# Attention and per-unit MLP in one software pipeline: the order of the steps within a double step, and where a group's rarer steps stand

## The diff under test

On every engine the sequence of a step is put in another order, and the places (k) of the rare steps in a group change with it. On ACT an even step was exponentials 0, projection, rare steps, exponentials 1; it becomes inner unit, exponentials 0, projection, exponentials 1, and all other rare steps stand in odd steps. On DVE both row maxima stand ahead of the copy of the turned probabilities. On PE the inner unit of an even step stands right behind the scores. The turn of the next context moves from k=5 to k=1, that of the next queries from k=9 to k=11, the MLP's input from 6 and 7 to 7 and 9, and its inner units from 8 to 15 to 10 to 17, so that the last two, the sums and the output reach into the next group. No arithmetic is added or removed.

```diff
@@ -305,13 +305,13 @@
                 job["val", M] = len(job)
             if 0 <= K + 2 * AHEAD < NJ:
                 job["proj", K + 2 * AHEAD] = len(job)
-            if k == 6 and 0 <= g - 1 < NG:
+            if k == 1 and 0 <= g + 1 < NG:
+                job["ctx", g + 1] = len(job)
+            if k == 7 and 0 <= g - 1 < NG:
                 job["mlp_x", g - 1] = len(job)
-            if k == 7 and 0 <= g - 1 < NG:
+            if k == 9 and 0 <= g - 1 < NG:
                 job["mlp_s", g - 1] = len(job)
-            if k == 5 and 0 <= g + 1 < NG:
-                job["ctx", g + 1] = len(job)
-            if k == 9 and 0 <= g + 1 < NG:
+            if k == 11 and 0 <= g + 1 < NG:
                 job["query", g + 1] = len(job)
             if K % 2 and 0 <= M - 1 < NS:
                 job["out", M - 1] = len(job)
@@ -324,6 +324,9 @@
 
         def ring(kind, n):
             return RING[bank_of(kind, n)]
+
+        def unit_of_mlp(g, k):
+            return (g - 1, k - 10) if k >= 10 else (g - 2, k + 6) if k < 2 else (-1, 0)
 
         def place_of(M):
             return M // NM, M % NM // G, M % G
@@ -642,25 +645,29 @@
                 pool.wait_ge(res_ready.sem, res_ready.at(g - 1))
                 gp.tensor_tensor(x3b, x3, row(f_last[:, :]), ALU.add).then_inc(x3b_ready.sem, 1)
 
+            def prepare(g, n):
+                if n < 8:
+                    fetch(g, n)
+                elif n == 8:
+                    combine(g, 0)
+                elif n == 9:
+                    combine(g, 1)
+                elif n == 12:
+                    rsqrt(2, g)
+
             for K in range(-NK, NJ + NK):
                 g, k = K // NK, K % NK
-                f, n = (K + 3) // NK, (K + 3) % NK
-                if 1 <= f + 1 < NG:
-                    if n < 8:
-                        fetch(f + 1, n)
-                    elif n == 8:
-                        combine(f + 1, 0)
-                    elif n == 9:
-                        combine(f + 1, 1)
-                    elif n == 10:
-                        rsqrt(2, f + 1)
+                f, n = (K + 4) // NK, (K + 4) % NK
+                if k == 4 and 0 <= g - 1 < NG:
+                    rsqrt(3, g - 1)
+                if K % 2 == 0 and 1 <= f + 1 < NG:
+                    prepare(f + 1, n)
                 if 0 <= K < NJ:
                     scale_probs(K)
-                if 0 <= g - 1 < NG:
-                    if k == 3:
-                        rsqrt(3, g - 1)
-                    elif k == 4:
-                        add_last(g - 1)
+                if K % 2 == 1 and 1 <= f + 1 < NG:
+                    prepare(f + 1, n)
+                if k == 15 and 0 <= g - 1 < NG:
+                    add_last(g - 1)
 
         @block.scalar
         def _(act):
@@ -970,32 +977,39 @@
                 act.wait_ge(fd_done.sem, fd_done.at(g, 2))
                 sc.activation(fg, MACC[:, :], ACT.Copy).then_inc(fg_ready.sem, 1)
 
-            for K in range(-NK, NJ + NK + 1):
+            for K in range(-NK, NJ + NK + 8):
                 M, g, k = K // 2, K // NK, K % NK
-                if 0 <= g - 2 < NG and k == 0:
-                    mlp_sums(g - 2)
-                if K % 2 == 0 and 0 <= M < NS:
-                    exponentials(M, 0)
-                if 0 <= K + 2 * AHEAD < NJ:
-                    projected(K + 2 * AHEAD)
-                if 0 <= g - 1 < NG:
-                    if k == 5:
-                        normalise3(g - 1)
-                    elif k == 6:
-                        mlp_high(g - 1)
-                    elif k == 7:
-                        scale_high(g - 1)
-                    elif k >= 8:
-                        mlp_inner(g - 1, k - 8)
-                if 0 <= g + 1 < NG:
-                    if k == 5:
-                        context_high(g + 1)
-                    elif k == 8:
-                        normalise2(g + 1)
-                    elif k == 9:
-                        query_high(g + 1)
-                if K % 2 == 0 and 0 <= M < NS:
-                    exponentials(M, 1)
+                u, c = unit_of_mlp(g, k)
+                if K % 2 == 0:
+                    if 0 <= u < NG:
+                        mlp_inner(u, c)
+                    if 0 <= M < NS:
+                        exponentials(M, 0)
+                    if 0 <= K + 2 * AHEAD < NJ:
+                        projected(K + 2 * AHEAD)
+                    if 0 <= M < NS:
+                        exponentials(M, 1)
+                else:
+                    if 0 <= K + 2 * AHEAD < NJ:
+                        projected(K + 2 * AHEAD)
+                    if 0 <= u < NG:
+                        mlp_inner(u, c)
+                    if 0 <= g - 2 < NG and k == 5:
+                        mlp_sums(g - 2)
+                    if 0 <= g - 1 < NG:
+                        if k == 5:
+                            normalise3(g - 1)
+                        elif k == 7:
+                            mlp_high(g - 1)
+                        elif k == 9:
+                            scale_high(g - 1)
+                    if 0 <= g + 1 < NG:
+                        if k == 1:
+                            context_high(g + 1)
+                        elif k == 9:
+                            normalise2(g + 1)
+                        elif k == 11:
+                            query_high(g + 1)
 
 
         @block.vector
@@ -1424,41 +1438,39 @@
                 dve.wait_ge(stored.sem, stored.at(g - 1))
                 v.tensor_tensor(flat(res), MACC[:, :], flat(x3b), ALU.add).then_inc(res_ready.sem, 1)
 
-            for K in range(-NK, NJ + NK + 3):
+            for K in range(-NK, NJ + NK + 14):
                 M, g, k = K // 2, K // NK, K % NK
                 if K % 2 == 0:
                     if 0 <= M < NS:
                         row_max(M, 0)
+                        row_max(M, 1)
                     if 0 <= M - 1 < NS:
                         turned_probs(M - 1, 0)
                     if 0 <= M < NS:
-                        row_max(M, 1)
                         row_scale(M, 0)
                 else:
                     if 0 <= M - 1 < NS:
                         turned_probs(M - 1, 1)
                     if 0 <= M < NS:
                         values(M)
-                if 0 <= g - 2 < NG and k == 2:
-                    result(g - 2)
-                if 0 <= g - 1 < NG:
-                    if k == 3:
-                        residual3(g - 1)
-                        moments3(g - 1)
-                    elif k == 6:
-                        mlp_low(g - 1)
-                    elif k == 7:
-                        scale_low(g - 1)
-                if 0 <= g + 1 < NG:
-                    if k == 5:
-                        context_low(g + 1)
-                    elif k == 7 and g + 1 > 0:
-                        moments2(g + 1)
-                    elif k == 9:
-                        query_low(g + 1)
-                if K % 2:
-                    if 0 <= M < NS:
                         row_scale(M, 1)
+                    if 0 <= g - 1 < NG:
+                        if k == 3:
+                            residual3(g - 1)
+                            moments3(g - 1)
+                        elif k == 7:
+                            mlp_low(g - 1)
+                        elif k == 9:
+                            scale_low(g - 1)
+                    if 0 <= g + 1 < NG:
+                        if k == 1:
+                            context_low(g + 1)
+                        elif k == 7 and g + 1 > 0:
+                            moments2(g + 1)
+                        elif k == 11:
+                            query_low(g + 1)
+                    if 0 <= g - 2 < NG and k == 13:
+                        result(g - 2)
                     if 0 <= M - 1 < NS:
                         head_rows1(M - 1)
 
@@ -1799,11 +1811,14 @@
                                      start=(M % NM == 0 and c == 0), stop=(half == 1 and c == HQ - 1), skip_group_check=True)
                 last.then_inc(wo_done.sem, 1)
 
-            for K in range(-NK, NJ + NK + 2):
+            for K in range(-NK, NJ + NK + 8):
                 M, g, k = K // 2, K // NK, K % NK
+                u, c = unit_of_mlp(g, k)
                 if K % 2 == 0:
                     if 0 <= M < NS:
                         scores(M)
+                    if 0 <= u < NG:
+                        inner(u, c)
                     if 0 <= K + 2 * AHEAD < NJ:
                         project(K + 2 * AHEAD)
                     if 0 <= M - 1 < NS:
@@ -1817,27 +1832,27 @@
                         values(M)
                     if 0 <= K + 2 * AHEAD < NJ:
                         project(K + 2 * AHEAD)
-                if 0 <= g - 1 < NG:
-                    if k == 6:
-                        mlp_in(g - 1)
-                    elif k == 7:
-                        mlp_scale(g - 1)
-                    elif k >= 8:
-                        inner(g - 1, k - 8)
-                    if k == 12:
```

(34 more changed lines are left out.)

## The computation

```python
def _L1_xattn_ref(query, key, value, w_q, w_k, w_v, w_o):   # 16 heads of 64
    q = (query @ w_q).reshape(B, Q, HEADS, HEAD_DIM).transpose(0, 2, 1, 3)
    k = (key @ w_k).reshape(B, Kl, HEADS, HEAD_DIM).transpose(0, 2, 1, 3)
    v = (value @ w_v).reshape(B, Kl, HEADS, HEAD_DIM).transpose(0, 2, 1, 3)
    scores = jnp.einsum('bhqd,bhkd->bhqk', q, k) * scale
    attn = jax.nn.softmax(scores, axis=-1)
    out = jnp.einsum('bhqk,bhkd->bhqd', attn, v)
    out = out.transpose(0, 2, 1, 3).reshape(B, Q, HEADS * HEAD_DIM)
    return out @ w_o

def _L1_ffn_ref(x, Win, bin_, W1, b1, W2, b2, Wout, bout):  # 64 units, 16 inner
    s = jnp.einsum('btd,dm->btm', x, Win) + bin_
    h = jax.nn.relu(s[..., None] * W1 + b1)
    g = jnp.einsum('btmh,mh->btm', h, W2) + b2
    return jnp.einsum('btm,md->btd', g, Wout) + bout

x = x + _L0_xattn_ref(_layernorm(x), ctx_1024, ctx_1024, ...)
x = x + _L0_ffn_ref(_layernorm(x), ...)
x = x + _L1_xattn_ref(_layernorm(x), ctx_1024, ctx_1024, w_q, w_k, w_v, w_o)
x = x + _L1_ffn_ref(_layernorm(x), Win, bin_, W1, b1, W2, b2, Wout, bout)
```

## The kernel as it stood

| what | value |
|---|---|
| time, median of 3 | 982.38 us (981.62 to 983.1) |
| profiled execution, its own time | 984.6 us |
| profiled span | 982.9 us |
| PE busy in the span | 852.5 us (87%) |
| DVE, ACT, POOL busy | 60%, 59%, 46% |
| ACT copy of a projection, 128x512 (L919) | 612 ns |
| DVE copy of turned probabilities, 128x512 (L1379) | 689 ns |
| DVE row maxima, 128x512 (L1369) | 685 ns |
| ACT inner unit, 128x512 (L966), 500 to 910 us | 809 ns |

### Profiler output for the unedited kernel

The page is one execution under the profiler, slowest core; times in us unless marked ns, Lnnn a source line. Parts: engine busy times, 40 slices in busy tenths (PEclk is TensorE's granted clock), DMA queues, the critical chain, the costliest instruction groups (busy, mean ns, idle before and its releaser), DMA issues.

```text
span 982.9 us, 18756 instructions
## 1 busy us (share of the span) xinstructions
PE 852.5 (87%) x6194; PEld 608.6 (62%) x6194; DVE 591.7 (60%) x1514; ACT 580.1 (59%) x1865; POOL 455.5 (46%) x502
## 2 busy tenths in 40 slices
PE   2799999997479799988998998999989989899965
PEld 1345545443357588866776776776767767677741
DVE  4446877776657566644666566575656665756640
ACT  3456655544347566646666757667576666676733
POOL 3224577755322245634556464464554634723320
PEclk9997766555589899989999999999999999999985
DMA  6101111000265555520000010010100100000000
GB/s 189 72 12 44 33 42 33 20 20 22 84 188 173 153 174 168 169 82 20 12 17 7 9 36 1 15 32 3 39 4 12 33 2 17 18 2 12 2 12 11
DMA packets 51504, 49.03 MB, mean 50 GB/s; under 512 B 8256, under 2 KB 37968, under 8 KB 51408
## 3 DMA queue, kind: packets, MB, share of 16 engines
q1 hardware_dynamic: 47312, 39.44, 13.3%
q0 software_dynamic: 4096, 8.40, 2.9%
HBM read 31.04 MB, written 16.78 MB: 49 GB/s over the span
## 4 chain that ended last, share of the span: by engine, by line
PE 41%; ACT 12%; DVE 8%; issue 5%; DMA 1%; SPq 0%; POOL 0%; ACTq 0%; DVEq 0%; POOLq 0%
ACT fzone L927 6%; PE bank L1469 5%; PE bank L1475 5%; PE pair L1709 5%; PE bank L1786 5%; PE bank L1471 4%; PE bank L1470 4%; PE bank L1798 3%; ACT fzone L686 2%; PE bank L1768 2%; DVE fzone L1369 2%; PE bank L1760 2%; PE pair L1469 2%; PE pair L1470 2%; PE pair L1471 2%
## 5 line engine op out<-in xcount | busy, mean ns | idle before, releaser
L927 ACT ACTIVATE fzone<-pair,fzone 128x128 f32<-128x128 f32 x512 | 182.4, 379 | 130.7 <-DVE fzone L1369 130.7
L637 POOL TENSOR_TENSOR fzone<-fzone 128x512 f32<-128x512 f32 x128 | 133.2, 1041 | 192.0 <-DVE fzone L1374 190.2
L1475 PE MATMUL bank<-ident,fzone 128*128 128x128 f32 x888 | 147.9, 294 | 49.9 <-ACT fzone L686 27.2
L1475 PEld LDWEIGHTS bank<-ident,fzone 128*128 128x128 f32 x888 | 111.0, 150 | 96.1 <-ACT fzone L686 33.5
L1379 DVE COPY fzone<-bank 128x512 f32<-128x512 f32 x128 | 88.2, 689 | 48.7 <-PE bank L1475 46.6
L927 ACT ACTIVATION_READ_ACCUMULATOR fzone<-pair,fzone 128x1 f32 x512 | 111.4, 218 | 0.0
L548 POOL DMA_INDIRECT routed<-fzone,idx x64 | 63.6, 994 | 95.3 <-issue 86.3
L1369 DVE TENSOR_REDUCE fzone<-pair 128x4 f32<-128x512 f32 x128 | 87.5, 685 | 22.4 <-PE pair L1709 22.2
L1332 DVE SCALAR_TENSOR_TENSOR rzone<-bank,rzone 128x512 fp32r<-128x512 f32 x92 | 63.4, 691 | 58.7 <-ACT rzone L868 58.2
L919 ACT ACTIVATE fzone<-bank 128x512 f32<-128x512 f32 x128 | 78.3, 612 | 13.0 <-PE bank L1471 11.8
L1072 DVE TENSOR_TENSOR fzone<-pair,fzone 128x512 f32<-128x512 f32 x64 | 44.2, 690 | 66.7 <-ACT fzone L745 42.1
(11 more groups left out here) (273 smaller groups left out, 1862.7 us busy)
## 6 DMA issues: line engine op xcount, KB each, us to landing
fzone<-in_L_ffn_w_dram SPq DMA_DIRECT2D x46, 256.0 KB, 3.0
fzone<-routed SPq DMA_DIRECT2D x23, 256.0 KB, 3.9
yout<-fzone SPq DMA_DIRECT2D x23, 256.0 KB, 4.2
routed<-fzone SPq DMA_DIRECT2D x17, 256.0 KB, 3.3
fzone<-in_ctx_dram SPq DMA_DIRECT2D x16, 256.0 KB, 3.1
fzone<-in_x_dram SPq DMA_DIRECT2D x8, 256.0 KB, 2.9
out_dram<-fzone SPq DMA_DIRECT2D x8, 256.0 KB, 2.4
routed<-fzone,idx POOLq DMA_INDIRECT x64, 2.3
```

The costliest lines, as they stand in the source:

```text
L637: gp.tensor_tensor(pr[Q % 4], pr[Q % 4], pm[Q % 4][:, 2, :].unsqueeze(2).to_broadcast([P, HQ, P]), ALU.mult).then_inc(p_ready.sem, 1)
L927: last = sc.activation(pr[Q % 4][:, c, :], ABANK[i][:, P * c:P * c + P], ACT.Exp, bias=m[:, 0, c:c + 1], accum_out=m[:, 1, c:c + 1])
L1475: last = pe.transpose(dst[:, P * b:P * b + P], src[:, b, :], ident[:])
```

## A guess before measuring

The prediction took PE to bound the pipeline and summed 982.4 - 15 (waits) - 2 (tail) + 2 (queries) to about 967 us. It gave 8 chances in 10 for 953 to 980 us.

## Measured

Faster: a run takes 4.0% less time than it did.

The changed kernel takes 945.1 us against 982.74 us: ratio 0.9604, 95% interval 0.9562 to 0.9645 (medians of four executions each; the ratio is estimated over the fast ones and is not the quotient of the medians, 0.9617). The gain of 37.6 us is more than twice the 15 us that were forecast.

What follows compares the result with a forecast made beforehand.

Steps and rivals of the forecast that it cites:

- What bounds the pipeline: Whole pipeline: PE bounds it, busy 92.87 us of 100; the change can win only from PE's idle time.
- The share of the waits that would go: Pipeline, about 445 to 950 us: 40% of some 38 us of PE's named waits saved, 15 us.
- the two for the projection's copy: PE's two waits for the projection's copy on ACT, behind exponentials 1: half of them saved.
- that for GpSimd: PE's wait for GpSimd (POOL) in the pipeline: a part of it saved, not priced by itself.
- the four waits: Four of PE's waits between 500 and 910 us, each met six times, once a group: 23.8 of 31.6 us.
- The mechanism: On ACT, rare steps leave the place between the exponentials; the even inner unit fills the 0.69 us row maxima wait.
- The context: Context's turn, made four steps earlier: ends its own wait on PE, 3.1 us, almost wholly.
- The queries: Queries' turn, only one step before their projection: costs about 2 us back in all.
- Its way to a slower kernel: Eight groups: PE waits 1.5 us for queries, 1 us more at the values product; 995 us; slower has chance 0.09.
- The tail: Behind the pipeline: sums, copy and output of the last but one group's MLP leave the chain, 2 us saved.

## Afterwards

### Why the forecast went the right way and fell short by more than half

**Main cause.** The gain of 37.6 us comes from where in a group the rare steps stand, and not from the inner unit, the exponentials and the maxima standing first in a double step. With the new places and the old order the kernel took 944.5 us (ratio 0.9606 to the kernel before; the whole change has 0.9604). With the new order and the old places it took 981.8 us (ratio 0.9992). Of the 5.7 us that a group of 16 steps became shorter, the MLP's new places alone gave 3.46, the queries' 1.29 and the context's 1.15, each in a kernel of its own. Inside the MLP's part, one call can be named: the copy of the sums at the head of ACT's step k=0. Moved alone, to behind the exponentials of the same step, it took the double step from 9.81 to 8.21 us and the kernel to 971.84 us (ratio 0.9892). So for this one call, whose data come late, the place inside the step does count.

**What bounds the pipeline: right.** The forecast said that PE bounds it and that only PE's idle time can be won. PE was busy 459.4 of 499.3 us and is now busy 452.7 of 462.7 us.

**The share of the waits that would go: the step that failed.** The forecast took 40% of some 38 us of PE's waits, 15 us: almost all of the context's, half of the two for the projection's copy, a part of that for GpSimd. It gave no reason for the halves. PE's idle time in the pipeline fell from 39.9 to 10.0 us, by 75%, and none of the four waits is left as one that comes back in every group. The trace of before would have borne more: of the 5.4 us that PE stood idle in a group, all but 0.5 were in the double steps at k=0, 6 and 8, and from k=10 on, where most of the moved steps went, there was none.

**What the idle time doesn't show: left out of the sum.** PE's busy time fell by 6.7 us as well. Some 2 us of this only moved behind the last attention product; most of the rest are 0.7 us in each settled group. It fits in kind with the chains, where the first 512-column pass behind a wait takes 0.50 us in place of 0.23 us (0.43 us behind the scores without any wait), so that most waits that go take some busy time with them. How much of the 0.7 us this is stays open, for the order of the products moves busy time too: a group with the new places and the old order had more idle time than one of the changed kernel (1.0 against 0.4 us) and less busy time (57.8 against 58.3 us).

**The mechanism: wrong in the main.** The forecast explained the gain by rare steps leaving the place between the two exponentials, and by the inner unit filling ACT's wait for the maxima. But the wait of 7.8 us for a projection's copy, at k=0, hung on the copy of the MLP's sums: that stood ahead of the first exponentials, and the projection's copy behind them. The normalisation of k=8 moved out from between the exponentials left the time at 984.77 us (ratio 1.0022). It turned PE's wait for the projection's copy into one for the normalisation itself, since PE wanted its result one step later. Moving the queries' turn from k=9 to 11 with its normalisation at k=9 took that double step from 10.28 to 8.11 us. The normalisation leaves the place between the exponentials in both; alone that gained nothing, and what was added is one more step up to the turn that wants it. With the even inner units between the exponentials and all places new, the kernel was as fast as the changed one (944.5 against 945.1 us). The inner unit ahead of the exponentials took 44 us off the exponentials' idle time between 500 and 910 us and put 40 us in front of the inner units, at no gain in the kernel.

**The order alone can cost.** With everything rare behind the exponentials but at its old step, the copy of the MLP's input at k=6 held one of the two ring banks for longer, and PE waited 9.9 us for it in six groups. In a group that kept the full clock, the double step at k=6 took 10.69 us in place of 9.35, against 8.22 in place of 9.81 at k=0; six groups lost another 0.7 us each to a lower clock.

**The context: right in kind, too small.** The forecast gave the end of its wait, 3.1 us. Moved alone, it shortened the stretch of the scores by 6.8 us.

**The queries: wrong sign.** The forecast charged 2 us for the queries being turned one step ahead of their projection. Its way to a slower kernel priced this and the product with the values at 2.5 us in each of eight groups; that is 20 us and would give about 1002 us, not the 995 us it names. PE waits for their subtraction in no settled group, and the move by itself saves 8.9 us in the stretch of the scores. Between that turn and the first projection that needs it PE has the product with the values (1.02 us), the scores (1.09 us) and an inner unit, while the copy and the subtraction take 0.6 and 0.7 us. The distance in steps said little; the work that PE has in between says enough.

**The tail: about right.** The forecast had 2 us. The stretch from the last scores' start to the end became 1.3 us shorter: the sums and their copy left the chain, the last but one group's output product came back into it (1.71 us at the lower clock, granted 0.50, against 0.89 us in the pipeline). Not all of the 1.3 us is the change's: two products of the inner units took 0.51 us in place of 0.81 us there, in 3.4 us in which the clock was back at full.

ACT worked through its program in order here: at k=0 the exponentials wait behind a copy whose data come later than theirs. The Trainium skill, "TensorE: Matmul & The Clock Gate", section "Architectural detail: the array is 16× 32×32, not 1× 128×128", calls the queues of ACT and DVE strict FIFO. The trace agrees: that one copy cost 1.6 us a group.

**A second call of the same kind, on GpSimd.** In the kernel before, GpSimd does the layer norm of the next queries at the head of its step k=7, ahead of a division of probabilities that PE's turn waits for. The timeline of the kernel before (start, us, engine and line, in brackets the idle time before and its releaser):

```profile
727.80 0.20 POOL L507 TENSOR_TENSOR rstd<-mv,small 128x4 f32<-128x4 f32 x1 [4.53 <-DVE mv L1038]
...
729.63 2.20 POOL L637 TENSOR_TENSOR fzone<-fzone 128x512 f32<-128x512 f32 x2
...
730.73 0.66 PE L1475 MATMUL bank<-ident,fzone 128*128 128x128 f32 x4 [0.93 <-POOL fzone L637]
```

GpSimd stands still for 4.53 us until DVE has the moments, and the division (L637) starts only at 729.6 us. This is the wait of 5.5 us for GpSimd. It stayed at 5.5 us or more in the kernels with the queries' or the context's places alone, and is gone in those with the MLP's, which hold the change of GpSimd's order too. Its share of the MLP's 3.5 us was not measured by itself.

**Open.** Why the MLP's places give 3.5 us a group is only partly shown: 1.6 us come with the sums' copy. The double steps at k=6 and 8 together went from 19.6 to 18.9 us with these places alone. In the kernel before, DVE does the split of the MLP's scale at k=7 (it waits 1.84 us for ACT's half) and then the moments for the next queries, ahead of the next maxima, and ACT's exponentials wait 3.37 us there:

```profile
725.65 0.74 DVE L1418 SCALAR_TENSOR_TENSOR rzone<-bank,f_cols,rzone 64x512 fp32r<-64x512 f32 x1 [1.84 <-ACT rzone L957]
726.43 0.87 DVE L1034 BATCH_NORM_STATS2 stats<-fzone 128x6 f32<-128x128 f32 x4
...
728.27 0.68 DVE L1369 TENSOR_REDUCE fzone<-pair 128x4 f32<-128x512 f32 x1
```

```profile
728.99 0.37 ACT L927 ACTIVATE fzone<-pair,fzone 128x128 f32<-128x128 f32 x1 [3.37 <-DVE fzone L1369]
```

A kernel with only the moments, or only GpSimd's work, moved was not tried. Whether the mere sum of ACT's work at k=5 to 9 counts is open too: the context's move alone gave 1.15 us a group, but left the double step at k=8 at 10.28 us.

### What to carry to other kernels

In a software pipeline, list for every rare step when its data are ready and when its result is wanted, and give each its own stretch of the period; a step whose data come late in the same step must not stand at the head of another engine's queue. Apart from such a step, whether rare work stands before or behind the frequent work of the bottleneck's helpers mattered less here than how much lies between it and its consumer, and that is best counted in the bottleneck's own work. Take the bottleneck's idle time stretch by stretch over one period: here three of eight stretches held nearly all of it, and 75% of it came back.

### What the runs showed of the hardware that was not expected

A wait inside the busy pipeline can cost clock as well. In the kernel with the new order and old places, a stretch of 3.3 us with PE busy for 1.39 us was followed by 3.4 us at the lower of the two clock levels, in six of eight groups. In them the double step took 11.1 to 12.2 us, 10.69 us in a settled group without it. That group had the same wait (1.65 us, against 1.64 us), and 3.3 us with PE busy for 1.42 us, and kept its clock; so such a wait is not enough, and what decides is not shown. In the kernel with the MLP's places alone the same happened once, behind waits of 1.01 and 0.62 us, and that group took 62.6 us in place of 61.0; the settled groups beside it had the same two waits and kept the clock. The kernels before and after kept the full level through the whole pipeline.
